# Three edge tiles to a group, rows normalised first and 22 gathers ahead of the branch, in a graph layer with experts

## Chip, cores, metric

The kernel runs on one core of a Trainium2 chip. The metric is device time of one execution in microseconds (us), the median of the runs shown. The core's engines are TensorE (PE, and PEld for its weight loads), VectorE (DVE), ScalarE (ACT), GpSimd (POOL) and SyncE (SP).

## What is computed

3125 nodes of 256 float32 values, 103125 edges sorted by their target node, 8 relations, 8 experts. Three graph layers, linear attention beside them, then a mixture of experts with the two best of eight:

```python
edge_index = jnp.stack([src, dst])
xn = _layernorm(x, axis=-1)
x = x + gnn(xn, weights, roots, biases, edge_index, edge_type) + mix(xn[None], W_qkv, W_out, b_out)[0]
x = x + ffn(_layernorm(x, axis=-1)[None], Wr, br, ln_g, ln_b, W1, b1, W2, b2)[0]

def rgcn_layer(x, W, root, bias, src, dst, seg):          # gnn: three of these; relu, relu, sigmoid
    agg = segment_sum(x[src], seg, num_segments=8 * 3125)  # seg = type * 3125 + dst
    return einsum('rnd,rde->ne', agg.reshape(8, 3125, -1), W) + x @ root + bias
```

In `ffn` each token's softmax over 8 experts gives its two best; each expert scales the normalised row, multiplies by W1 (256x1024), applies an exact GELU and multiplies by W2 (1024x256); the two results are added with their weights.

## The kernel before

**Edges.** The 806 edge tiles of 128 edges are taken in 25 spans of 33 (`SPAN`; the last has 14), one span for each tile of 128 nodes. For each edge tile POOL gathers 128 source rows from DRAM by an indirect DMA (`gather`, L573) into one of 33 slots; DVE builds a one-hot matrix of 16 nodes by 8 relations for 11 tiles at a time (`hot`, L1172); PE multiplies rows by one-hot in two matmuls for the two halves of the 256 columns (L1585), into one of three PSUM banks in turn; DVE adds that bank into a ring of accumulators at the tile's first node (`win_row`, L1202). PE may run two tiles ahead of the adds. A float32 matmul stands as two records in the trace.

**The ring of indices.** 33 slots of indices in three parts of 11. ACT refills a part (`ring`, L668) when PE has finished that part's tiles of the span before, and then POOL issues 11 gathers. POOL can so be up to 33 tiles ahead of PE.

**Beside the tiles.** While span m's tiles run, the node tile of span m-1 is finished: `whole` gives its accumulators free for reading (tile `READY`), PE multiplies them by the relations' weights in six pieces (`PIECES`, tiles 9 to 14, L1472 and L1479), ACT applies the nonlinearity (`POST`), DVE clears the accumulators (`clean`, tile `ZERO`, L1155). In layer 0 the attention's projections run beside the spans, in layer 1 its keys, context and output. All of this is one hand-written order: each engine walks the tiles u = 0 to 32 and does at each u what the constants at the top of the file tie to that u.

**Layer 2.** Here DVE also adds the node's row to the result and normalises it (`x2_node`, `y_node`, `xn2_node`, tiles `X2`, `YN`, `XN2`), PE turns it and multiplies by the router's weights (`YTURN`, `ROUTE`), DVE finds the two experts (`route`, tile `RT`), PE counts who goes where (`dealt`, tile `RT_MM`), DVE makes positions (`route_pos`, `RT_POS`), and POOL scatters the rows. From span 6 DVE picks the two fullest experts for the next span (`pick_slot`, tiles `PICK`), and from span 7 each span also runs two of these slots of 128 rows through their expert. `PLACE` holds the tiles for each slot: PE turns the rows (`turn`), DVE scales them (`scale`, L1114), PE does the hidden layer in two halves (`h0`, `h1`, L1533), ACT the GELU (L744), PE the output (`out`, L1548), DVE the bias (`bias`). The spans 0 to 8 of layer 2 are written out, 9 to 22 are a loop of pairs, 23 and 24 are written out again. After that the other slots and the combination follow.

**The start.** SP loads x in five groups of five node tiles, ACT loads the edges. DVE waits for all edges, prepares indices, windows and one-hot numbers, finds out whether the windows hold for these edges, then takes the statistics of all 25 node tiles, sets the flag, and normalises; SP stores the rows, and when all are stored and the flag is set POOL, ACT, PE and DVE read the flag and branch: the spans above, or a general path that isn't run here.

Of the kernel before, what the change touches and what calls it, by code (L numbers as in the profile page):

```python
# [12 lines left out]
P = 128  # L13
# [25 lines left out]

WN = 16  # L40
# [3 lines left out]
TC = P * REL  # L44


READY, ZERO = 8, 17
SPAN_INV = -(-(1 << 16) // SPAN)
ROWS = (-(-ETILES // P)) * P
assert all((n + SPAN) * SPAN_INV >> 16 == (n + SPAN) // SPAN for n in range(ROWS))  # L50
# [14 lines left out]
EC = -(-ETILES // P)  # L65
FULL_C = EDGES // (P * P)
FULL_R = (EDGES - FULL_C * P * P) // P
REST = EDGES - FULL_C * P * P - FULL_R * P
# [22 lines left out]
LAST_PLACE = (dict(turn=0, scale=1, h0=2, h1=5, out=8, bias=9), dict(turn=-1, scale=-1, h0=-1, h1=-1, out=-1, bias=-1))  # L91
EPS = 1e-5
ARENA = 38300
# [4 lines left out]
def gps_layer(nc, x, src, dst, etype, gw, groots, gbias, wqkv, wout, bout,  # L98
              Wr, br, ln_g, ln_b, W1, b1, W2, b2, out):
    ctx = ExitStack()  # L100
    with ctx:
# [39 lines left out]
        def carve(n):  # L141
# [12 lines left out]
        idx_i = carve(EC * P).bitcast(I32)  # L154
        loc = carve(EC * P)
        code = carve(EC * P)
# [11 lines left out]
        e_src = carve(EC * P).bitcast(I32).rearrange("p (c n) -> p c n", c=EC)  # L168
        e_dst = carve(EC * P).bitcast(I32).rearrange("p (c n) -> p c n", c=EC)
        e_typ = carve(EC * P).bitcast(I32).rearrange("p (c n) -> p c n", c=EC)  # L170
        e_srcf = carve(EC * P).rearrange("p (c n) -> p c n", c=EC)
        e_dstf = carve(EC * P).rearrange("p (c n) -> p c n", c=EC)
        e_code = carve(EC * P).rearrange("p (c n) -> p c n", c=EC)
        e_loc = carve(EC * P).rearrange("p (c n) -> p c n", c=EC)
        e_off = carve(EC * P).rearrange("p (c n) -> p c n", c=EC)
# [90 lines left out]
        EDGE_BANKS = (0, 1, 2)  # L266
        E_HID, E_OUT = 6, 5
# [4 lines left out]
        names = """edge_in gb_in wrel_in mixw_in ffw_in win_out win_in out_st  # L272
            const pads agg_clean src_made edges_made edge_turned edge_back viol_sum flag_set
            var_made sd_made xn_made
            ix_ready hot_ready tile_mm tile_add folded node_ready stage_full agg_zero node_mm hn_made
# [113 lines left out]
        def _(sp):  # L389

            sp.wait_ge(S["pads"], 1)
            for g in range(NG):
                full = min(TG * (g + 1), NT - 1)
                sp.dma_start(xtok[:, TG * g:full, :], x[TG * g * P:full * P, :].rearrange("(t p) d -> p t d", p=P)).then_inc(s_x[g], 16)
            sp.dma_start(xtok[0:LAST, NT - 1, :], x[(NT - 1) * P:N_NODES, :]).then_inc(s_x[NG - 1], 16)
# [12 lines left out]
            sp.wait_ge(S["edge_back"], 6)  # L408
# [134 lines left out]
        def _(pool):  # L543
# [19 lines left out]
            nc.gpsimd.memset(agg_w, 0.0).then_inc(S["agg_clean"], 1)  # L563

            for g in range(NG):
                pool.wait_ge(s_first[g], 16)
            pool.wait_ge(S["flag_set"], 1)
            for l in range(LAYERS):
# [21 lines left out]
                with pool.If(outside < 1):  # L590
                    def span(s):
                        for a, n in chunks_of(s):
                            wait(pool, "ix_ready", CHUNKS * l + CPS * s.m + a + 1)
# [10 lines left out]
                with pool.Else():  # L604
# [6 lines left out]
                    with pool.Fori(0, NT) as t:  # L611
                        first = (NT * l + t) * CHUNKS
                        with pool.Fori(0, CHUNKS // 2 - 1) as p:
# [4 lines left out]
                        if final:  # L618
                            pool.wait_ge(S["zero_st"], 16 * NT)
                            scatter(t, 0)  # L620
                pool.nop(nofuse=True)
# [14 lines left out]
        def _(act):  # L636

            act.wait_ge(S["pads"], 4)
            at0, at1 = FULL_C * P * P, FULL_C * P * P + FULL_R * P
            for a, e in ((src, e_src), (dst, e_dst), (etype, e_typ)):  # L640
                act.dma_start(e[:, 0:FULL_C, :], a[0:at0].rearrange("(c p l) -> p c l", p=P, l=P)).then_inc(S["edge_in"], 16)
                act.dma_start(e[0:FULL_R, FULL_C, :], a[at0:at1].rearrange("(p l) -> p l", l=P)).then_inc(S["edge_in"], 16)
                act.dma_start(e[FULL_R:FULL_R + 1, FULL_C, 0:REST], a[at1:EDGES].rearrange("(p l) -> p l", p=1)).then_inc(S["edge_in"], 16)

            def edge_back(b, o, n0, n1):
                act.wait_ge(S["edge_turned"], b + 1)
                nc.scalar.copy(o[:, n0 * P:n1 * P], bank[b][:, 0:(n1 - n0) * P]).then_inc(S["edge_back"], 1)

            edge_back(0, idx_i, 0, 4)
            edge_back(1, idx_i, 4, EC)  # L650
            act.wait_ge(S["edges_made"], 1)
            act.dma_start(win_dram.rearrange("(c p) -> p c", p=P), e_wini).then_inc(S["win_out"], 16)
            edge_back(2, loc, 0, 4)
            edge_back(3, loc, 4, EC)
            edge_back(4, code, 0, 4)
            edge_back(5, code, 4, EC)

            act.wait_ge(S["var_made"], 1)
# [232 lines left out]
        def _(dve):  # L891
# [61 lines left out]
            for g in range(NG):  # L953
                normed(g)
# [835 lines left out]
```

## Time and profile before

| | |
|---|---|
| median of 3 runs | 3637.98 us (3637.97 to 3639.69) |
| the profiled execution | 3636.02 us, its span 3634.0 us |
| busy of the span: PE, PEld | 2867.2 us, 2517.0 us |
| busy of the span: POOL, DVE, ACT | 2394.2 us, 1845.6 us, 466.6 us |
| mean granted TensorE clock | 0.862 |
| chain that ended last: POOL, issue, PE, DVE | 49%, 21%, 20%, 5% |

Busy shares are means over stages that differ. The chain of work that ended last is followed back from the last instruction; "issue" is time in which the engine waited for nothing that the profile shows. A matmul's end is modelled, so the start of the next instruction tells more than a matmul's duration. In the timeline, a bracket tells how long the engine had been idle and what released it.

### The profile page before, as it was taken

To read this page: it belongs to the slowest core of one execution; us is meant where nothing else is said; L and a number is where in the kernel's file an instruction comes from. 1 tells how busy PE (TensorE), PEld (TensorE's weight loads), DVE (VectorE), ACT (ScalarE), POOL (GpSimd) and SP (SyncE) were. 2 spreads that over 40 slices of the span, in tenths; PEclk is the share of its full clock that TensorE was granted. 3 is DMA by queue.
4 is the path that set the end of the run, shared out by engine and by line. 5 is a ranking of instruction groups with operands and counts; after the bars stand their busy time and mean duration, and the time that the engine had idled before them with its cause. 6 is when DMAs were issued, how large, how long until landed. Compare 5 with 4: busy or idle time off the path is not lost.

```text
span 3634.0 us, 58886 instructions
## 1 busy us (share of the span) xinstructions
PE 2867.2 (79%) x16222; PEld 2517.0 (69%) x16222; DVE 1845.6 (51%) x4417; ACT 466.6 (13%) x1231; POOL 2394.2 (66%) x2536
## 2 busy tenths in 40 slices
PE   2888887788886888888888878888887887888791
PEld 1777776677766677767776657777777777777791
DVE  5555555555545454554545445566655555655212
ACT  0000000000000000000000000012322222222330
POOL 3777777777757777777777757777666565664005
PEclk9888888888888778887888877789999999999895
DMA  5444444444444333333333333346655555655653
GB/s 151 135 133 134 134 135 147 133 134 134 136 128 140 108 108 108 109 108 108 108 109 109 108 103 106 105 136 213 189 174 182 174 175 183 194 168 168 218 180 112
DMA packets 274394, 511.91 MB, mean 141 GB/s; under 512 B 60719, under 2 KB 179208, under 8 KB 274122
## 3 DMA queue, kind: packets, MB, share of 16 engines
q0 software_dynamic: 120864, 330.20, 31.3%
q1 hardware_dynamic: 150000, 178.85, 15.2%
q10 hardware_dynamic: 3386, 1.24, 0.1%
q8 instruction: 53, 0.87, 0.1%
q14 instruction: 91, 0.75, 0.1%
HBM read 453.69 MB, written 56.42 MB: 140 GB/s over the span
## 4 chain that ended last, share of the span: by engine, by line
POOL 49%; issue 21%; PE 20%; DVE 5%; DVEq 3%; DMA 1%; ACT 1%; ACTq 1%; POOLq 0%; SPq 0%
POOL arena L573 47%; PE bank L1585 4%; PE bank L1548 3%; PE bank L1533 3%; PE bank L1479 3%; PE bank L1719 2%; PE bank L1729 2%; DVEq L1188 2%; DVE arena L1202 1%; POOL arena L632 1%; PE bank L1472 1%; ACT arena L744 0%; PE bank L1410 0%; DVE arena L1172 0%; DVE arena L1114 0%
## 5 line engine op out<-in xcount | busy, mean ns | idle before, releaser
L573 POOL DMA_INDIRECT arena<-rows_dram,arena x2418 | 2289.5, 947 | 950.1 <-issue 752.9
L1585 PE MATMUL bank<-arena 128*128 128x128 f32 x9672 | 1702.8, 323 | 507.4 <-DVE arena L1202 284.1
L1585 PEld LDWEIGHTS bank<-arena 128*128 128x128 f32 x9672 | 1498.7, 225 | 708.1 <-DVE arena L1202 353.3
L1202 DVE TENSOR_TENSOR arena<-arena,bank 128x256 f32 x2418 | 1019.2, 422 | 1372.0 <-PE bank L1585 1054.2
L1479 PE MATMUL bank<-arena 128*128 128x256 f32 x2400 | 596.0, 388 | 0.0
L1479 PEld LDWEIGHTS bank<-arena 128*128 128x128 f32 x2400 | 443.1, 197 | 47.4
L1172 DVE TENSOR_TENSOR arena<-bank,arena 128x1408 f32<-128x1408 f32 x222 | 355.5, 1604 | 19.8 <-issue 19.7
L1533 PE MATMUL bank<-arena 128*128 128x128 f32 x1152 | 169.8, 309 | 85.0 <-DVE arena L1114 42.2
L668 ACT COPY arena<-arena 128x11 int32 (+1 forms) x222 | 44.3, 202 | 1416.0 <-PE bank L1585 1399.1
L1533 PEld LDWEIGHTS bank<-arena 128*128 128x128 f32 x1152 | 156.9, 219 | 97.0 <-issue 96.9
L632 POOL DMA_INDIRECT arena<-xs_dram,pos x50 | 48.5, 969 | 169.3 <-DMA xs_dram<-arena 154.4
L1155 DVE MEMSET arena<- 128x2048 f32 x73 | 128.8, 1765 | 44.9 <-issue 21.8
L1548 PE MATMUL bank<-arena 128*128 128x256 f32 x576 | 133.2, 384 | 1.1 <-ACT arena L744 1.1
L585 POOL DMA_INDIRECT xs_dram<-arena x50 | 49.6, 993 | 109.6 <-DVE pending L1082 97.1
L1548 PEld LDWEIGHTS bank<-arena 128*128 128x128 f32 x576 | 107.5, 192 | 16.3 <-issue 1.9
L744 ACT ACT_TABLE_LOAD x53 | 68.0, 1283 | 359.4 <-PE bank L1533 359.4
L1410 PE MATMUL bank<-ident,arena 128*128 128x128 f32 x312 | 77.2, 338 | 33.5 <-issue 24.7
L1472 PE MATMUL bank<-arena 128*128 128x256 f32 x300 | 103.3, 475 | 0.0
L744 ACT ACTIVATE arena<-bank,b1c 128x128 f32<-128x128 f32 x288 | 82.1, 369 | 41.1 <-PE bank L1533 40.4
L1472 PEld LDWEIGHTS bank<-arena 128*128 128x128 f32 x300 | 60.4, 224 | 37.1 <-issue 30.7
L710 ACT ACTIVATE arena<-bank 128x256 f32<-128x256 f32 x50 | 19.3, 385 | 457.1 <-PE bank L1479 457.1
L1719 PEld LDWEIGHTS bank<-arena 128*128 128x128 f32 x640 | 76.8, 197 | 1.1 <-issue 0.3
(201 smaller groups left out, 1274.0 us busy)
## 6 DMA issues: line engine op xcount, KB each, us to landing
arena<-in_L_ffn_W_dram SPq DMA_DIRECT2D x112, 512.0 KB, 4.3
arena<-in_L_ffn_W_dram SPq DMA_DIRECT2D x44, 1024.0 KB, 11.2
arena<-rows_dram,arena POOLq DMA_INDIRECT x2418, 2.8
xs_dram<-zrow SPq DMA_DIRECT2D x25, 1152.0 KB
arena<-xs_dram SPq DMA_DIRECT2D x56, 128.0 KB, 2.3
xs_dram<-arena SPq DMA_DIRECT2D x56, 128.0 KB, 2.4
rows_dram<-arena SPq DMA_DIRECT2D x50, 128.0 KB, 2.0
arena<-in_L_gnn_weights_dram SPq DMA_DIRECT2D x6, 1024.0 KB, 8.8
```

The source lines that it names most:

```text
L573: nc.gpsimd.indirect_dma_start(out=gath[:, slot, :], out_offset=None, in_=rows_dram[l], in_offset=bass.IndirectOffsetOnAxis(ap=idx_ring[:, ...
L632: nc.gpsimd.indirect_dma_start(out=back[b][:, j, :], out_offset=None, in_=xs_dram, in_offset=bass.IndirectOffsetOnAxis(ap=pos[:, g * TG + ...
L744: m = nc.scalar.activation(hTe[:, h * HC // 2 + q, :], bank[E_HID][:, q * P:(q + 1) * P], ACT.Gelu, bias=b1c[:, bass.ds(e, 1), h * HC // 2 ...
L1155: nc.vector.memset(agg[:, :, :, at:at + P], 0.0).then_inc(S["agg_zero"], 1)
L1172: nc.vector.tensor_tensor(onehot[:, CH * half:CH * half + n, :], bank[IOTA_BANK][:, 0:WC].unsqueeze(1).to_broadcast([P, n, WC]), loc[:, ba ...
L1202: nc.vector.tensor_tensor(acc, acc, bank[EDGE_BANKS[u % 3]][:, 0:KD * WC].rearrange("p (k r n) -> p k r n", k=KD, r=REL), ALU.add).then_in ...
L1472: nc.tensor.matmul(o, hT[0 if general else place_of(t, par) // P][:, k * P:(k + 1) * P], wroot[:, k, :], start=False, stop=False)
L1479: m = nc.tensor.matmul(o, agg[:, k, r, at:at + P], wrel[:, k, r * D:(r + 1) * D], start=False, stop=c == CALLS - 1)
L1533: m = nc.tensor.matmul(bank[E_HID][:, q * P:(q + 1) * P], w1e[:, j, (h * HC // 2 + q) * P:(h * HC // 2 + q + 1) * P], xsT[c][:, j, :], sta ...
L1548: m = nc.tensor.matmul(o, hTe[:, q, :], w2e[:, q, :], start=q == 0, stop=q == HC - 1)
L1585: mm = nc.tensor.matmul(bank[EDGE_BANKS[u % 3]][:, k * WC:(k + 1) * WC], gath[:, slot, k * P:(k + 1) * P], onehot[:, slot, :], start=True, ...
L1719: m = nc.tensor.matmul(o, w1s[c][:, k, q * P:(q + 1) * P], xsT[c][:, k, :], start=k == 0, stop=k == KD - 1)
```

## The change

Three edge tiles form a group with one range of 16 nodes. The edge arrays are laid out 384 edges to a row in place of 128, and PE turns them in three parts. A group has one PSUM bank: PE does the first half's matmul of each of its tiles as they come and accumulates, and at the group's last tile it does the second half's matmuls of all three. DVE adds once a group. Steps of DVE that are tied to a tile now run behind the add of that tile's group; the constants of the order are changed (routing, picks, slots, x2 and after). The ring's parts are refilled after whole groups. ACT's `early_gelu` reads its expert number after its wait.

At the start x is loaded first; ACT holds the loads of `dst` and `etype` until the fourth group of x has landed; DVE takes the statistics and normalises group by group, ACT takes five roots in place of one; POOL converts the sources; DVE prepares the edges after that and sets the flag at the end of its preparations. ACT fills the first two parts of the ring, and POOL issues the first 22 gathers of layer 0 before it waits for the flag. The general path skips these gathers too.

The core of the diff:

```diff
+GT = 3
+SG = SPAN // GT
+GROUPS = -(-ETILES // GT)
+AHEAD = 2
-READY, ZERO = 8, 17
+READY, ZERO = 3, 6
-STAGE, LAST_STAGE, POST, TURN, BACK = 4, 11, 19, 23, 26
+STAGE, LAST_STAGE, POST, TURN, BACK = 4, 11, 17, 23, 26
-PREP = dict(bias=1, turn=2, stage=4, qkv=6, qkv_out=9)
+PREP = dict(bias=1, turn=5, stage=6, qkv=8, qkv_out=11)
-X2, YN, XN2, DEV1, DEV2, YBACK, YTURN, ROUTE = 21, 24, 27, 22, 25, 30, 26, 31
+X2, YN, XN2, DEV1, DEV2, YBACK, YTURN, ROUTE = 20, 23, 26, 21, 24, 28, 27, 1
-EC = -(-ETILES // P)
+GE = GT * P
+EC = -(-GROUPS // P)
-RT, RT_MM, RT_POS = 2, 4, 6
-PICK = (9, 12)
-PLACE = (dict(turn=0, scale=1, h0=3, h1=7, out=16, bias=18), dict(turn=17, scale=19, h0=21, h1=24, out=28, bias=30))
+RT, RT_MM, RT_POS = 5, 7, 11
+PICK, LAST_PICK = (14, 17), (13, 13)
+PLACE = (dict(turn=0, scale=2, h0=4, h1=8, out=16, bias=20), dict(turn=17, scale=20, h0=22, h1=25, out=29, bias=32))
...
         @block.gpsimd
+            pool.wait_ge(S["src_in"], 3 * 16)
+            nc.gpsimd.tensor_copy(e_srcf, e_src).then_inc(S["src_made"], 1)
             for g in range(NG):
                 pool.wait_ge(s_first[g], 16)
+            for a in range(AHEAD):
+                pool.wait_ge(S["ix_ready"], a + 1)
+                for j in range(CH):
+                    nc.gpsimd.indirect_dma_start(
+                        out=gath[:, CH * a + j, :], out_offset=None, in_=rows_dram[0],
...
             pool.wait_ge(S["flag_set"], 1)
...
         @block.scalar
             def ring(l, s, a, half, n):
-                wait(act, "tile_mm", ETILES * l + (CH * (q - CPS + 1) if not isinstance(q, int) or q >= CPS else 0))
+                used = -(-CH * (half + 1) // GT)
+                wait(act, "group_mm", GROUPS * l + (SG * (s.m - 1) + used if a < CPS and not is_first(s) else SG * s.m + used if a >= CPS else 0))
             def early_gelu(s, h):
-                e = act.value_load(slot_e[0:1, bass.ds(s, 1)], min_val=0, max_val=EXP - 1)
                 if h == 0:
                     wait(act, "e_out", s)
-                act.wait_ge(S["e_hid"], 2 * s + h + 1)
+                wait_apart(act, "e_hid", 2 * s + h + 1)
+                e = act.value_load(slot_e[0:1, bass.ds(s, 1)], min_val=0, max_val=EXP - 1)
...
         @block.vector
+            spread(0)
+            for g in range(1, NG):
+                spread(g)
+                normed(g - 1)
+            normed(NG - 1)
             dve.wait_ge(S["const"], 1)
-            dve.wait_ge(S["edge_in"], 9 * 16)
-            nc.vector.tensor_copy(e_srcf, e_src).then_inc(S["src_made"], 1)
+            dve.wait_ge(S["edge_in"], 6 * 16)
...
+                        for q in range(groups):
+                            us = range(GT * q, min(GT * (q + 1), tiles))
+                            g = GROUPS * l + SG * s.m + q
+                            if not is_first(s) and q == READY:
+                                whole(l, t, (s.i,) if not s.par else (), g)
+                            if not is_first(s) and q == ZERO:
+                                clean(l, t, place_of(t, s.par))
...
+                            wait(dve, "group_mm", g + 1)
+                            wait(dve, "tile_add", g)
+                            acc = agg[:, :, :, bass.ds(wins[q], WN)]
+                            nc.vector.tensor_tensor(acc, acc, bank[EDGE_BANKS[q % 3]][:, 0:KD * WC].rearrange("p (k r n) -> p k r n", k=KD, r=REL),
+                                                    ALU.add).then_inc(S["tile_add"], 1)
+                            key(us[-1])
+                            for u in us:
+                                beside(u)
+                                a = u // CH
+                                if u % CH == CH - 1 and not is_last(s) and not (is_int(s.m, NSPAN - 2) and a == 2):
                                     hot(s, a + CPS, a, LAST_CHUNK if is_int(s.m, NSPAN - 2) and a == 1 else CH)
...
         @block.tensor
-                                wait(pe, "tile_add", ETILES * l if is_first(s) and u < 3 else n - 2)
-                                for k in range(KD):
-                                    mm = nc.tensor.matmul(bank[EDGE_BANKS[u % 3]][:, k * WC:(k + 1) * WC],
-                                                          gath[:, slot, k * P:(k + 1) * P], onehot[:, slot, :], start=True, stop=True)
-                                mm.then_inc(S["tile_mm"], 1)
+                                q, first, last = u // GT, u % GT == 0, u % GT == GT - 1 or u == tiles_of(s) - 1
+                                if first:
+                                    g = GROUPS * l + SG * s.m + q
+                                    wait(pe, "tile_add", GROUPS * l if is_first(s) and q < 3 else g - 1 if q < 2 else g - 2)
+                                nc.tensor.matmul(bank[EDGE_BANKS[q % 3]][:, 0:WC], gath[:, slot, 0:P], onehot[:, slot, :], start=first, stop=last)
+                                if last:
+                                    for v in range(GT * q, u + 1):
+                                        mm = nc.tensor.matmul(bank[EDGE_BANKS[q % 3]][:, WC:2 * WC], gath[:, v, P:2 * P], onehot[:, v, :],
+                                                              start=v == GT * q, stop=v == u)
+                                    mm.then_inc(S["group_mm"], 1)
```

## Rows read from the trace of the kernel before

**Rows 1.** The page, costliest groups: busy us, mean ns of one | idle before
```profile
L573 POOL DMA_INDIRECT arena<-rows_dram,arena x2418 | 2289.5, 947 | 950.1 <-issue 752.9
```

**Rows 2.** Timeline: start us, us, engine, line, operation; layer 0's first and last gather
```profile
61.68 1.11 POOL L573 DMA_INDIRECT arena<-rows_dram,arena  x1 [54.35 <-ACT arena L668]
...
1069.01 0.95 POOL L573 DMA_INDIRECT arena<-rows_dram,arena  x1 [0.30 <-issue]
```

**Rows 3.** Windows: stretch, us, busy us of PE, PEld, DVE, ACT, POOL; clock, DMA, GB/s
```profile
2126.00:2433.00 307.00, 244.21 (x1207) 212.37 (x1206) 174.24 (x434) 28.34 (x66) 230.48 (x243) 0.75 0.39 112
...
2743.30:2851.50 108.20, 86.65 (x563) 79.05 (x563) 61.41 (x187) 28.19 (x60) 66.14 (x71) 0.94 0.56 177
```

**Rows 4.** Timeline of the start, DVE: first edge operation, statistics, normalised rows
```profile
22.21 0.63 DVE L903 CAST arena<-arena 128x896 f32<-128x896 int32 x1 [22.09 <-DMA arena<-in_edge_type_dram]
...
34.70 8.26 DVE L935 BATCH_NORM_STATS2 stats<-xtok 128x6 f32<-128x256 f32 x25
...
45.60 8.15 DVE L949 TENSOR_SCALAR hT_all<-xtok,mv,rstd 128x256 f32<-128x256 f32 x25
```

**Rows 5.** Chain that ended last, in order of time: last store of rows; POOL's branch
```profile
53.79 5.76 DMA rows_dram<-hT_all
...
1091.64 1.00 POOLq L589
...
1093.78 0.94 POOL arena L573
```

**Rows 6.** DMA issues of the first 62 us: engine, KB each, median us to landing
```profile
xtok<-in_x_dram SPq DMA_DIRECT2D x4, 640.0 KB, 8.9
```

**Rows 7.** Timeline: a gather on POOL and the DVE operation beside it
```profile
75.61 0.95 POOL L573 DMA_INDIRECT arena<-rows_dram,arena  x1 [0.30 <-issue]
...
75.88 0.41 DVE L975 TENSOR_SCALAR arena<-xtok,mv,rstd 128x256 f32<-128x256 f32 x1
```

**Rows 8.** Timeline of PE in one span of layer 2's stretch, 2801 to 2845
```profile
2801.38 0.58 PE L1505 MATMUL bank<-wr_sb,arena 128*128 128x8 f32 x4 [0.74 <-issue]
...
2808.93 3.62 PE L1533 MATMUL bank<-arena 128*128 128x128 f32 x16 [1.51 <-DVE arena L1114]
...
2830.21 3.63 PE L1548 MATMUL bank<-arena 128*128 128x256 f32 x16
...
2833.68 0.61 PE L1585 MATMUL bank<-arena 128*128 128x128 f32 x4
2834.13 0.38 PE L1410 MATMUL bank<-ident,arena 128*128 128x128 f32 x2
...
2837.99 2.02 PE L1533 MATMUL bank<-arena 128*128 128x128 f32 x16 [1.69 <-DVE arena L1114]
...
2842.71 2.02 PE L1533 MATMUL bank<-arena 128*128 128x128 f32 x16 [1.36 <-ACT arena L744]
```

**Rows 9.** Timeline of DVE in the same span
```profile
2808.82 0.16 DVE L1053 COPY arena<-bank 128x8 f32<-128x8 f32 x1
...
2810.33 0.17 DVE L1064 TENSOR_TENSOR arena<-arena 128x8 f32<-128x8 f32 x1
...
2826.44 0.16 DVE L1093 MAX8 arena<-pending 128x8 f32<-128x8 f32 x1
...
2829.19 0.42 DVE L1202 TENSOR_TENSOR arena<-arena,bank 128x256 f32 x1 [0.35 <-DVE pending L1102]
...
2831.89 1.76 DVE L1155 MEMSET arena<- 128x2048 f32 x1 [0.38 <-issue]
...
2836.91 0.73 DVE L1114 TENSOR_SCALAR arena<-bank,gcols,bcols 128x128 f32<-128x128 f32 x2 [0.50 <-issue]
...
2838.52 0.42 DVE L1018 TENSOR_TENSOR xtok<-xtok,arena 128x256 f32 x1
...
2840.04 1.62 DVE L1172 TENSOR_TENSOR arena<-bank,arena 128x1408 f32<-128x1408 f32 x1
```

**Rows 10.** Waits, 2743.3 to 2851.5: who for whom, us in total, times, longest
```profile
PE bank L1585 <- DVE arena L1202: 10.2, 5, 7.0
```

More of the change, by code:

```diff
@@ new lines, in _, with edge_back @@
+            for g in range(NG):
+                act.wait_ge(S["var_made"], g + 1)
+                nc.scalar.activation(rstd[:, TG * g:TG * (g + 1)], mv[:, TG * g:TG * (g + 1), 1], ACT.Sqrt).then_inc(S["sd_made"], 1)
+            def edge_back(n, o, c):
+                act.wait_ge(S["edge_turned"], n + 1)
+                nc.scalar.copy(o[:, c * GE:(c + 1) * GE].rearrange("p (g j) -> p j g", j=GT),
+                               bank[TURNED[n]][:, 0:GE].rearrange("p (j g) -> p j g", j=GT)).then_inc(S["edge_back"], 1)
@@ L655, in _ @@
-            edge_back(4, code, 0, 4)
-            edge_back(5, code, 4, EC)
-            act.wait_ge(S["var_made"], 1)
-            nc.scalar.activation(rstd[:, :], mv[:, :, 1], ACT.Sqrt).then_inc(S["sd_made"], 1)
+            for c in range(EC):
+                edge_back(EC + c, loc, c)
+            for c in range(EC):
+                edge_back(2 * EC + c, code, c)
             act.wait_ge(S["win_out"], 16)
@@ new lines, in span, with beside @@
+                        tiles = tiles_of(s)
+                        groups = -(-tiles // GT)
+                        _, wins = nc.values_load_multi_w_load_instructions(
+                            win_row[0:1, bass.ds(SG * s.m, groups)], engines=(dve.engine,), min_val=0, max_val=RING - 1,
+                            skip_runtime_bounds_check_because="masked when they were made")
+                        def beside(u):
+                            if not is_first(s):
+                                if final and u == X2:
+                                    x2_node(t)
+                                if final and u == YN:
+                                    y_node(t)
+                                if final and u == XN2:
+                                    xn2_node(t, 1 - s.par, t - 1)
+                            if final and not (is_first(s) or is_int(s.m, 1)):
+                                if u == RT:
+                                    route(s.m - 2)
+                                if u == RT_POS:
+                                    route_pos(s.m - 2, s.par, s.m - 3)
+                            if final and picks(s) is not None:
+                                for c in range(2):
+                                    if u == (LAST_PICK if is_last(s) else PICK)[c]:
+                                        pick_slot(2 * picks(s) + c)
+                            if final and early(s) is not None:
+                                for c in range(2):
+                                    if u == places(s)[c]["scale"]:
+                                        early_scale(early(s), c)
+                                    if u == places(s)[c]["bias"]:
+                                        early_bias(early(s), c, early_o)
+                            if l == 0 and u == PREP["bias"]:
+                                bias_in(s.m)
+                            if l == 1 and not is_first(s) and not is_last(s) and u == MIX_ADD:
+                                mix_node(t)
```

211 lines of the change are left out of this document (90 added, 121 removed).

## The prediction

> **What bounds the kernel now.** Read first the page's costliest groups, then the windows by stage, then POOL's timeline, and only then single rows. The largest group is the gather on POOL, 2418 of 947 ns [rows 1]. The timeline shows them at a steady pace: layer 0's first begins at 61.68, its last, the 806th, at 1069.01 [rows 2], so (1069.01 - 61.68)/805 = 1.251 us each with the gap between two, and no hole in a thousand us. Layers 0 and 1 are thus bound by POOL's issue alone. The windows tell the same of the first seven spans of layer 2: 307 us, 43.9 a span [rows 3], which is 33 gathers (41.3) and two scatters of about the same price. The next window is another stage: a pair of spans takes 108.2 us, 54.1 a span, while POOL is busy for 66 of them, PE for 87 and DVE for 61 [rows 3]. No engine is full. Here each span also carries two expert slots, and PE, DVE and ACT hand work to one another; the time is the sum of handovers. This stretch has 17 full spans (7 to 23). The last stage (experts' tail, combine) is not touched.
>
> So the change is worth what it does at two places: the start, which moves the first gather, and the 17 spans of handovers. Elsewhere fewer adds on DVE buy nothing, as POOL's pace stands.
>
> **The start.** Before: DVE waits for all edges until 22.21, prepares them until 34.70, then takes statistics (34.70 to 45.60 with root and reciprocal) and normalises (8.15) [rows 4]; the last store of rows begins at 53.79 and lands 5.76 later [rows 5], and the first gather is at 61.68. After: statistics and normalising come first, a group of five tiles at a time. The first group of rows can't land before some 5 us and took about 9 [rows 6]: start at 5 to 10. DVE's work is 10.9 + 8.15 = 19.0 [rows 4], plus four more sets of small linked steps, about 4 (estimate: four steps of 0.2 to 0.3 each time): it ends at 28 to 33. The last store then lands 4 to 6 later, after which a gather starts: 33 to 39. I take 35, nearer the early end, because the loads now run ahead of two of the three edge lists. The indices are ready in time: POOL casts the sources while it is idle, and ACT's three copies back and two copies into the ring come behind the fifth root and beside the last store. If that cover is missing, each us that ACT is late is a us of the end. Gain 26.7, ends 23 to 29.
>
> Against it stands the branch, which now lies between the 22nd and the 23rd gather. At a layer's start POOL's read of the flag takes 1.00, and the next gather comes at 1093.78, 2.1 after the read began [rows 5]: +2.1, ends 0 and 3. The flag is in time: edges' preparation of 12.5 [rows 4] is 1152/896 as wide, 16, so it is set near 35 - 6 + 16 + 2 = 47 where the 22 gathers end at 35 + 27.5 = 62.5. The slack of 15 also covers DVE's new wait for the copies back, and behind DVE the later first one-hot tiles: the ring holds 33 gathers, so POOL next needs PE at about 78.
>
> The early gathers now run beside DVE's casts and scalings. In the trace a gather begun at 75.61 took 0.95 although DVE ran a 128x256 scaling from 75.88 [rows 7], so I charge nothing. The Trainium skill speaks against this place: "SBUF — State Buffer", section "Who interferes with whom", says that DVE's copies, casts and scalings can hold a port pair that GpSimd needs to write descriptors, and that the loser waits for the whole instruction. By the rule some 3 us would be lost (an estimate: each such pass of the preparation once); the trace does not agree with it at this row.
>
> Net of the start: -26.7 + 2.1 = **-24.6** (ends -29 and -20). It is kept to the end of layer 0, since POOL runs without a hole.
>
> **Layers 0, 1 and the head of layer 2.** 22 of 33 adds of 0.42 go from each span. POOL's pace hides them: 0. A ring part is refilled after 12, 24 or 33 tiles in place of 11, 22, 33; POOL is some 20 gathers away from it: 0, and one tile (1.25) at a span if that slack were gone. At a layer's end the second half of the last group comes after the last gather: +0.2, left out.
>
> **The 17 spans.** PE's matmuls are the same in number: a tile is 0.45 (2833.68 to 2834.13) [rows 8], 0.22 for each half; now the first halves come tile by tile and the three second halves in a burst of 0.67 at the third. What changes is when DVE may begin: a step tied to tile u runs only after the add of u's whole group. I follow each handover in a span, against the plain span around 2802 to 2854.
>
> 1. Start of the span. PE's first hidden layer waits for DVE: last add, bias, one-hot part, window loads, an add, scaling. The same steps remain, with an add less and a burst more: 0. The router's matmuls, which cost 0.74 of idle time and about 0.8 of work ahead of it [rows 8], now stand inside that wait: -1.5.
> 2. Dealt counts (tile 7). The routing steps moved from tile 2 to tile 5. PE ends the group at tile 5, DVE then needs 0.35 to begin, 0.42 to add, 2810.33 + 0.17 - 2808.82 = 1.7 to route [rows 9], 0.3 back; PE has two half tiles (0.45) meanwhile. New idle 2.3. Before, the first hidden layer covered it.
> 3. Second slot's hidden layer (tile 22). Queued on DVE behind tile 17's group are add, second pick, the clearing of a stage, add of tiles 18 to 20, x2, the first slot's bias, and the scaling for which PE waits. From the end of the burst at 17: 0.35 + 0.34; pick 2829.19 - 2826.44 = 2.75; gap 0.3 and memset 1.76; 0.25 + 0.34; x2 2840.04 - 2838.52 = 1.5; bias 0.35; gap 0.55 and scaling 0.73 [rows 9]; 0.35 to PE: 9.6. PE meanwhile has tiles 18 to 22, 2.0 with the burst. Idle 7.6, where it is 1.69 now [rows 8]: +5.9. Before, the pick was at tile 12 and the clearing ran beside the first slot's output matmuls (3.47, 2830.21 to 2833.68) [rows 8, 9]; tile 17 comes behind these, so nothing hides the pick any longer.
> 4. Its second half (tile 25). ACT refills the ring ahead of the activation, and that wait is for tile 23's group: from the end of the hidden matmuls 0.9 for tile 23, 0.55 for wait and copy, then what lies between 2837.99 + 2.02 and 2842.71, 2.7 [rows 8]; less 1.35 of PE's tiles: idle 2.8, now 1.36: +1.4.
> 5. Its output (tile 29) waits for the second root's table load, +0.6; two or three waits for adds of 0.2 go, -0.6. They cancel.
>
> Sum 8.1. One thing may be returned: the span's first hidden layer took 3.62, the next 2.02 for the same matmuls [rows 8], as PE had idled and the granted clock was at the lower of its levels (1.2 against 2.4 GHz); with the router inside the wait it may stay up: -1.6. So **+6.5 a span**. Low end 4.4: all small gaps (about 2) hidden. High end 9.7: the clock returns nothing and drops at the 7.6 of idle too (+1.6). Over 17 spans +110 (75 to 165). POOL is no bound there (43.9 a span). The loop's turns cost the same.
>
> **Sum**, against the profiled execution's 3636.0: 3636.0 - 24.6 + 110 = 3721. That execution lies 2 under the runs' median, which I leave. **Forecast: 3720 us**, slower.
>
> **Rivals.**
> A: the start pays and the stretch stays at 54.1. For it: DVE is released of 22 adds, 13.9 us of in-order time at 0.63 each, and of two of three window loads a span; were DVE's queue the stretch's bound, the new stalls would be paid from that. Against: DVE is busy for 61 of 108 and step 3 hangs on PE's tile 17. 3636.0 - 24.6 = 3611. It decides if the stretch gains or loses under 1 a span.
> B: DVE's adds are the bound and the stretch nears the gathers' pace, say 48 a span: 17 x 6.1 = 104 less, 3507. For it: the waits list PE's edge matmuls behind the adds. Against: in the pair of spans it is 10.2 us in 5 waits, 7.0 of it one wait at the loop's turn, where DVE itself stood still [rows 10]; the adds' own share is 3.2.
> C: nothing measurable: the stretch eats just the start's gain, 1.4 a span: 3636. That the start does not do what it says, the flag coming after the gathers, needs 15 us of lateness; I give it no time of its own.
>
> **How the numbers follow.** Forecast 0.58, A 0.19, B 0.18, C 0.05. A measurement of this kernel can tell about 0.2%, 7 us. Slower by more: 0.59; within: 0.05; faster: 0.36 (A and B without crumbs). The forecast's own range is 3685 to 3780; to hold 8 in 10 the range takes in C, A and the slow edge of B: 3580 to 3780.
>
> **What would show it.** The first gather at 33 to 39 and a hole of about 2 after the 22nd; gathers without holes to the end of layer 0 near 1045; pairs in the stretch at 117 to 128; before the second slot's hidden matmuls an idle time of 7 to 8 released by DVE's scaling, before the dealt counts one of 2. I am wrong if DVE starts tile 17's steps earlier than PE's order allows, or if pairs come below 108.

## The result, and the profile after

| | before | after |
|---|---|---|
| median of 8 runs | 3637.98 us | 3807.12 us (3802.32 to 3814.37) |
| the profiled execution's span | 3634.0 us | 3805.8 us |
| mean granted TensorE clock | 0.862 | 0.840 |

The ratio is 1.0465, 95% interval 1.0454 to 1.0477: slower by 169 us where 82 were forecast, and outside the range. The sign was right; the size was not.

The page of the changed kernel, costliest groups:

```profile
L590 POOL DMA_INDIRECT arena<-rows_dram,arena x2396 | 2269.6, 947 | 916.2 <-issue 752.8
...
L1278 DVE TENSOR_TENSOR arena<-arena,bank 128x256 f32 x807 | 340.5, 422 | 2232.2 <-PE bank L1643 2126.7
...
L1584 PE MATMUL bank<-arena 128*128 128x128 f32 x1152 | 222.0, 372 | 254.9 <-DVE arena L1152 170.4
```

The gather costs what it cost [rows 1] (22 of them stand on a line of their own now). DVE has 807 adds left and is busy for 31% of the span in place of 51%. What has grown is the last row: 255 us of idle time ahead of the experts' hidden matmuls, 170 of it waiting for DVE's scaling. In the kernel before it was 85, with 42 for the scaling:

```profile
L1533 PE MATMUL bank<-arena 128*128 128x128 f32 x1152 | 169.8, 309 | 85.0 <-DVE arena L1114 42.2
```

POOL's timeline, the start and the turn from layer 0 to layer 1:

```profile
37.73 1.16 POOL L581 DMA_INDIRECT arena<-rows_dram,arena  x1 [26.05 <-DMA rows_dram<-hT_all]
...
40.44 1.75 POOL L581 DMA_INDIRECT arena<-rows_dram,arena  x1 [0.30 <-issue]
...
65.00 1.09 POOL L581 DMA_INDIRECT arena<-rows_dram,arena  x1 [0.30 <-issue]
66.39 0.95 POOL L590 DMA_INDIRECT arena<-rows_dram,arena  x1 [0.30 <-issue]
...
1047.47 0.95 POOL L590 DMA_INDIRECT arena<-rows_dram,arena  x1 [0.30 <-issue]
1075.40 0.95 POOL L590 DMA_INDIRECT arena<-rows_dram,arena  x1 [26.98 <-issue]
```

The first gather comes 23.95 us earlier [rows 2]. Between the 22nd and the 23rd, where the branch lies, there is the same 0.30 as everywhere. But layer 0's gathers take 1009.74 in place of 1007.33, and from the last to layer 1's first there are 27.93 in place of 24.77 [rows 2, 5]. At layer 2's first gather 18.7 us are left of the gain (first the changed kernel, then the kernel before):

```profile
2110.10 0.94 POOL L590 DMA_INDIRECT arena<-rows_dram,arena  x1 [27.48 <-ACT arena L701]
```

```profile
2128.79 0.94 POOL L573 DMA_INDIRECT arena<-rows_dram,arena  x1 [27.76 <-ACT arena L668]
```

The window over one pair of spans of the stretch, from a first slot's hidden layer to the next but one:

```profile
2737.40:2867.90 130.50, 92.22 (x565) 85.56 (x565) 43.00 (x143) 26.12 (x58) 66.99 (x71) 0.87 0.47 149
```

The pair takes 130.5 us where it took 108.2 [rows 3]; PE is busy for 92 of them, in part at the lower clock (0.87 against 0.94).

One span there, PE's timeline:

```profile
3002.61 0.36 PE L1564 MATMUL bank<-arena,tri 128*128 128x8 f32 x2 [1.86 <-DVE arena L1102]
...
3023.52 0.38 PE L1461 MATMUL bank<-ident,arena 128*128 128x128 f32 x2
...
3025.08 0.61 PE L1639 MATMUL bank<-arena 128*128 128x128 f32 x4
3033.09 3.75 PE L1584 MATMUL bank<-arena 128*128 128x128 f32 x16 [7.40 <-DVE arena L1152]
...
3041.90 3.75 PE L1584 MATMUL bank<-arena 128*128 128x128 f32 x16 [3.20 <-ACT arena L777]
```

DVE's, just ahead of and in the 7.4 us for which PE waits:

```profile
3023.83 0.42 DVE L1278 TENSOR_TENSOR arena<-arena,bank 128x256 f32 x1 [3.79 <-PE bank L1643]
3024.16 0.16 DVE L1131 MAX8 arena<-pending 128x8 f32<-128x8 f32 x1
...
3027.09 1.76 DVE L1193 MEMSET arena<- 128x2048 f32 x1 [0.56 <-DVE pending L1140]
...
3029.49 0.42 DVE L1056 TENSOR_TENSOR xtok<-xtok,arena 128x256 f32 x1
...
3031.03 0.42 DVE L1162 TENSOR_TENSOR arena<-bank,arena 128x256 f32<-128x256 f32 x1
3032.01 0.73 DVE L1152 TENSOR_SCALAR arena<-bank,gcols,bcols 128x128 f32<-128x128 f32 x2 [0.55 <-issue]
```

And ACT's ahead of the second half:

```profile
3038.40 0.20 ACT L701 COPY arena<-arena 128x11 int32 x1 [7.18 <-PE bank L1643]
3039.32 1.28 ACT L777 ACT_TABLE_LOAD   x1 [0.72 <-issue]
3040.62 1.14 ACT L777 ACTIVATE arena<-bank,b1c 128x128 f32<-128x128 f32 x4
```

The three stalls of the forecast are all there, in their places and with their releasers: 1.86 ahead of the dealt counts (2.3 forecast), 7.40 (7.6) and 3.20 (2.8). From the end of tile 17's burst (3023.52, where the next matmul starts) to the hidden layer are 9.57 us (9.6 forecast). What the forecast lacked is in the durations: both halves of the second slot take 3.75 where both took 2.02 [rows 8]. The granted clock of the first of them, then of the same matmuls in the kernel before (the columns of rows 3):

```profile
3033.10:3036.60 3.50, 3.50 (x16) 3.50 (x17) 0.00 (x0) 0.00 (x0) 0.00 (x0) 0.50 0.40 111
```

```profile
2837.99:2840.00 2.01, 2.01 (x18) 2.01 (x19) 1.49 (x5) 0.00 (x0) 0.00 (x0) 1.00 0.85 284
```

0.50 is 1.2 GHz, 1.00 is 2.4 GHz. To place the loss, the span is cut at the starts of its four hidden halves on PE's timeline (A first slot, B second slot); means of 17 spans, in us:

| | A1 to A2 | A2 to B1 | B1 to B2 | B2 to next A1 | sum |
|---|---|---|---|---|---|
| before | 5.98 | 22.47 | 4.73 | 19.60 | 52.78 |
| after | 7.72 | 27.96 | 8.75 | 19.22 | 63.64 |
| difference | +1.74 | +5.49 | +4.02 | -0.38 | +10.87 |
| forecast | +0.7 | +5.9 | +1.4 | -1.5 | +6.5 |

(The forecast's returned clock, -1.6, stands in the first column beside its +2.3.) 17 x 10.87 = 185; with -18.7 at the start these are 166 of the 171.8 us by which the profiled execution is longer. Of the rest, 3.1 lie between layer 2's first gather and the first hidden half (at 2426.75, before 2442.34) and 2.6 behind the stretch; what causes them was not tried.

### The profile page after: what moved, and what is told of

Same layout as the page of the kernel before. It is cut to its first block, busy times and chain, and to the rows that moved or that the text cites. A ratio compares the mean times of both kernels' runs of the same rounds, so it can differ in the third digit from the quotient of the medians.

```text
span 3805.8 us, 51045 instructions
## 1 busy us (share of the span) xinstructions
PE 2902.5 (76%) x16228; PEld 2552.9 (67%) x16228; DVE 1180.2 (31%) x2813; ACT 447.2 (12%) x1220; POOL 2398.3 (63%) x2537
## 4 chain that ended last, share of the span: by engine, by line
POOL 46%; PE 25%; issue 20%; DVE 4%; DVEq 2%; DMA 1%; ACT 1%; ACTq 1%; POOLq 0%; SPq 0%
POOL arena L590 44%; PE bank L1584 6%; PE bank L1530 4%; PE bank L1599 3%; PE bank L1643 3%; PE bank L1639 2%; PE bank L1777 2%; PE bank L1787 2%; POOL arena L655 1%; ACT arena L777 1%; DVE arena L1193 1%; PE bank L1523 1%; DVEq L1228 1%; PE bank L1521 0%; DMA arena<-rows_dram,arena 0%
## 5 line engine op out<-in xcount | busy, mean ns | idle before, releaser
L1639 PE MATMUL bank<-arena 128*128 128x128 f32 x4836 | 1078.7, 330 | 446.7 <-DMA arena<-rows_dram,arena 398.2
L1639 PEld LDWEIGHTS bank<-arena 128*128 128x128 f32 x4836 | 851.3, 222 | 648.1 <-DMA arena<-rows_dram,arena 488.4
L1278 DVE TENSOR_TENSOR arena<-arena,bank 128x256 f32 x807 | 340.5, 422 | 2232.2 <-PE bank L1643 2126.7
L1643 PE MATMUL bank<-arena 128*128 128x128 f32 x4836 | 799.5, 310 | 0.0
L1643 PEld LDWEIGHTS bank<-arena 128*128 128x128 f32 x4836 | 732.9, 227 | 0.0
L1530 PEld LDWEIGHTS bank<-arena 128*128 128x128 f32 x2400 | 445.5, 198 | 49.4 <-issue 0.7
L1584 PE MATMUL bank<-arena 128*128 128x128 f32 x1152 | 222.0, 372 | 254.9 <-DVE arena L1152 170.4
L1584 PEld LDWEIGHTS bank<-arena 128*128 128x128 f32 x1152 | 209.3, 281 | 264.0 <-issue 264.0
L1599 PEld LDWEIGHTS bank<-arena 128*128 128x128 f32 x576 | 107.5, 192 | 23.9 <-issue 9.4
L1523 PEld LDWEIGHTS bank<-arena 128*128 128x128 f32 x300 | 61.8, 228 | 38.1 <-issue 31.3
L1777 PEld LDWEIGHTS bank<-arena 128*128 128x128 f32 x640 | 76.2, 196 | 1.1 <-issue 0.3
```

The lines of the kernel that those rows point to most:

```text
L1278: nc.vector.tensor_tensor(acc, acc, bank[EDGE_BANKS[q % 3]][:, 0:KD * WC].rearrange("p (k r n) -> p k r n", k=KD, r=REL), ALU.add).then_in ...
L1523: nc.tensor.matmul(o, hT[0 if general else place_of(t, par) // P][:, k * P:(k + 1) * P], wroot[:, k, :], start=False, stop=False)
L1530: m = nc.tensor.matmul(o, agg[:, k, r, at:at + P], wrel[:, k, r * D:(r + 1) * D], start=False, stop=c == CALLS - 1)
L1584: m = nc.tensor.matmul(bank[E_HID][:, q * P:(q + 1) * P], w1e[:, j, (h * HC // 2 + q) * P:(h * HC // 2 + q + 1) * P], xsT[c][:, j, :], sta ...
L1599: m = nc.tensor.matmul(o, hTe[:, q, :], w2e[:, q, :], start=q == 0, stop=q == HC - 1)
L1639: nc.tensor.matmul(bank[EDGE_BANKS[q % 3]][:, 0:WC], gath[:, slot, 0:P], onehot[:, slot, :], start=first, stop=last)
```

## The experiments

All times are medians; the kernel before took 3637.5 to 3639.1 us beside them. The table gives the same four pieces of a span for each.

| kernel | us | against after | A1-A2 | A2-B1 | B1-B2 | B2-A1 | sum |
|---|---|---|---|---|---|---|---|
| after | 3807.1 | | 7.72 | 27.96 | 8.75 | 19.22 | 63.64 |
| e1 | 3615.2 | -191.9 | 6.09 | 22.44 | 4.73 | 19.41 | 52.67 |
| e2 | 3756.6 | -50.5 | 8.28 | 25.49 | 8.48 | 19.04 | 61.30 |
| e3 | 3765.3 | -41.8 | 8.14 | 27.90 | 6.50 | 18.59 | 61.13 |
| e4 | 3705.7 | -101.4 | 7.94 | 23.53 | 7.35 | 19.12 | 57.94 |
| e5 | 3749.2 | -57.9 | 4.97 | 27.99 | 8.56 | 19.11 | 60.62 |
| e6 | 3768.2 | -39.0 | 7.81 | 28.21 | 7.09 | 18.32 | 61.44 |
| e7 | 3621.3 | -185.9 | 5.42 | 23.11 | 6.23 | 18.41 | 53.18 |
| e9 | 3598.2 | -208.9 | 5.21 | 22.15 | 4.73 | 19.72 | 51.82 |
| e10 | 3592.2 | -214.9 | 4.90 | 22.96 | 5.36 | 18.28 | 51.50 |

**e1, the start alone.** The kernel before with x first, the five roots, the sources on POOL and the 22 gathers:

```diff
+            for a in range(AHEAD):
+                pool.wait_ge(S["ix_ready"], a + 1)
+                for j in range(CH):
+                    nc.gpsimd.indirect_dma_start(
...
+            spread(0)
+            for g in range(1, NG):
+                spread(g)
+                normed(g - 1)
+            normed(NG - 1)
...
-            dve.wait_ge(S["edge_in"], 9 * 16)
...
+            dve.wait_ge(S["edge_in"], 6 * 16)
```

> The kernel before with the start part of the change alone: x first, rows normalised ahead of the edges' preparation, 22 gathers ahead of the branch; no groups of three. Theory (the parts add up; the start gave -18.7 us at layer 2's first gather in the changed kernel, of which +3.2 came from work at layer 0's end that only the groups move and +2.4 from layer 0's gathers): 3638 - 20 to -24, so 3614 to 3618, with pairs in the stretch at 107 to 109 us as before. Rival 1 (the start's gain is lost at layer 0's end or in the stretch, as order in time is reset there): 3630 to 3638. Rival 2 (the start itself also slows the stretch, by the data's place in SBUF or the edges' new layout): pairs above 112 us, over 3650.

3615.2 us, ratio 0.9943 (0.9926 to 0.9960): the theory. Spans are as before, so the whole loss of 192 us comes with the groups and the order that goes with them. (The start is not quite that of the changed kernel: the edges keep their old layout, and the first gather comes at 41.02.) One part of the expectation fell: from layer 0's last gather to layer 1's first there are 27.07 us here too (1048.17 to 1075.24), without groups. PE's timeline of e1 at the last span's projections, then that of the kernel before:

```profile
1043.24 2.77 PE L1451 MATMUL bank<-arena 128*128 128x128 f32 x12
1045.80 2.72 PE L1609 MATMUL bank<-arena 128*128 128x128 f32 x12
```

```profile
1063.60 1.50 PE L1427 MATMUL bank<-arena 128*128 128x128 f32 x12
```

The same twelve records take 2.77 in place of 1.50, and the granted clock there is 0.50 in place of 1.00 (windows 1043.3 to 1045.8 and 1063.6 to 1064.9). So the longer end comes with a lower clock, with or without groups. That the clock is its cause is not shown: e9, whose layer 0 is the same, has 2.71 for these records and yet 25.64 us.

**e2, the second pick at tile 14.**

```diff
-PICK, LAST_PICK = (14, 17), (13, 13)
+PICK, LAST_PICK = (14, 14), (13, 13)
```

> The changed kernel with one number altered: the second slot's pick at tile 14, beside the first slot's output matmuls, in place of tile 17. Theory (PE stands idle ahead of the second slot's hidden layer for the chain pick, memset, add, x2, bias, scaling on DVE that begins with tile 17's group): one pick of 2.75 us leaves that chain, the idle time falls from 7.4 to about 4.7, and the time by 2.75 x 17 = 47 us, more (up to 80) if the hidden layer's clock stays up: 3725 to 3762. Rival (the stretch is bound by something else, POOL's pace or PE's own work, and this idle time only shows it): within 7 us of the changed kernel, 3800 to 3814.

3756.6, as the theory had it: one pick of 2.75 less in the chain, and A2 to B1 is 2.47 shorter. DVE's chain does set that wait.

**e3, the same waits with PE kept at work.**

```diff
                 if h == 0:
                     pe.wait_ge(s_w1e, 16 * KD * (s + 1))
+                    if c == 1:
+                        wait_apart(pe, "e_act", 2 * s)
+                        for _ in range(28):
+                            nc.tensor.matmul(bank[E_HID][:, 0:P], ident[:, :], ones[:, :], start=True, stop=True)
                     wait(pe, "e_back", s + 1)
```

> The changed kernel with 28 more matmuls of 128 columns on PE, of the identity by ones, whose result is overwritten, in the idle time ahead of the second slot's hidden layer: DVE's chain is as long as before, and only the granted clock can differ. Theory (half of the stretch's excess over the forecast is the clock, which falls at the 7.4 us of idle time and stays at the lower level for both halves of the second slot's hidden layer and the tiles between, 8.85 us a span where the kernel before took 4.7): the hidden layer's 16 matmuls take 2.0 in place of 3.75, and the time falls by 2 to 4 us a span, 35 to 70 us: 3737 to 3772. Rival (the segment is long for its waits, not the clock): within 10 us, 3797 to 3817; slower if the added matmuls don't fit into the idle time: up to 3840.

3765.3: theory. PE's timeline of e3, and its window at the hidden half:

```profile
2995.96 6.42 PE L1583 MATMUL bank<-ones,ident 128*128 128x128 f32 x56
3003.32 2.02 PE L1588 MATMUL bank<-arena 128*128 128x128 f32 x16 [0.94 <-DVE arena L1152]
...
3009.88 2.02 PE L1588 MATMUL bank<-arena 128*128 128x128 f32 x16 [3.20 <-ACT arena L777]
```

```profile
3003.30:3005.30 2.00, 1.98 (x18) 2.00 (x19) 0.00 (x0) 0.00 (x0) 0.00 (x0) 1.00 0.49 131
```

A2 to B1 is as long as before the edit (27.90 and 27.96), so DVE is not helped; ACT's wait of 3.20 is there unchanged. Only the clock differs: 1.00 in place of 0.50, both halves of this span 2.02 in place of 3.75, and the mean of B1 to B2 is 2.25 shorter. Work that nobody uses makes the kernel 42 us faster.

**e4, the chain shortened.** e2's edit, the clearing a group earlier, and the slot's scaling and bias moved ahead of x2 at their tile:

```diff
-READY, ZERO = 3, 6
+READY, ZERO = 3, 5
...
+                            if final and early(s) is not None:
+                                for c in range(2):
+                                    if u == places(s)[c]["scale"]:
+                                        early_scale(early(s), c)
+                                    if u == places(s)[c]["bias"]:
+                                        early_bias(early(s), c, early_o)
                             if not is_first(s):
                                 if final and u == X2:
...
```

> The changed kernel with DVE's chain ahead of the second slot's hidden layer shortened: both picks at tile 14, the accumulators cleared one group earlier (group 5 in place of 6), and at the same tile the slot's scaling and bias ahead of x2. The work is the same, only its order on DVE differs. Theory (this chain is the main cause): from tile 17's burst there remain adds, bias and scaling, PE's idle time there falls from 7.4 to 1 to 2, the clock stays up, and the time falls by 6 to 10 us a span, 100 to 170: 3637 to 3707. Rival (each shortening only uncovers the next wait, or the adds of whole groups are what holds PE): the idle time falls but as much appears ahead of the second half or of the output; less than 50 us, above 3757.

3705.7, at the weak edge of the theory. PE's timeline of e4:

```profile
2848.69 2.02 PE L1584 MATMUL bank<-arena 128*128 128x128 f32 x16 [2.43 <-DVE arena L1152]
...
2855.25 3.49 PE L1584 MATMUL bank<-arena 128*128 128x128 f32 x16 [3.20 <-ACT arena L777]
```

The wait falls to 2.4, not to 1 to 2, and the rival has a share: ACT's 3.20 stays, and the clock now falls there, so that B1 to B2 keeps 2.6 of its 4.0.

**e5, the counts two tiles later.**

```diff
-RT, RT_MM, RT_POS = 5, 7, 11
+RT, RT_MM, RT_POS = 5, 9, 11
```

> The changed kernel with one number altered: PE's dealt counts at tile 9, behind the first slot's second hidden half, in place of tile 7. Theory (step 2: 1.86 us of idle time a span stands ahead of the counts, and the hidden half behind it starts at the lower clock): the half waits for the GELU alone, idle 0.7 to 0.9 in place of 1.86, so 1.0 to 1.9 us a span: 17 to 32 us less, 3775 to 3790. Rival (the wait moves whole to the GELU or to the tiles behind it): within 7 us of the changed kernel, 3800 to 3814.

3749.2: 57.9 less, twice what the theory had. PE's timeline of e5 at the first slot:

```profile
3038.37 0.83 PE L1643 MATMUL bank<-arena 128*128 128x128 f32 x6
3039.04 1.95 PE L1584 MATMUL bank<-arena 128*128 128x128 f32 x16
...
3042.74 0.28 PE L1564 MATMUL bank<-arena,tri 128*128 128x8 f32 x2
```

Neither the half nor the counts wait any longer; the tiles in between cover the GELU, where I had expected 0.7 to 0.9 of idle time. The second half takes 2.00 on average in place of 2.41. The profiled executions lie 55 us apart, of which 17 x 3.02 = 51 are in the spans; where the other 4 are stays open.

**e6, the ring's refill behind the GELU.**

```diff
                                             early_gelu(2 * early(s) + c, h)
+                                if u == places(s)[1]["h0"]:
+                                    ring(l, s, 1 + CPS, 1, LAST_CHUNK if is_int(s.m, NSPAN - 2) else CH)
...
-                                if not (is_int(s.m, NSPAN - 2) and a == 2):
+                                if not (is_int(s.m, NSPAN - 2) and a == 2) and not (final and early(s) is not None and a == 1):
```

> The changed kernel with ACT's refill of the second ring part placed behind the second slot's first GELU (tile 22) in place of ahead of it (tile 21), in the spans with slots. Theory (step 4: the GELU waits on ACT behind a refill that waits for the group of tiles 21 to 23): idle time ahead of the second hidden half falls from 3.2 to about 2, 0.9 to 1.3 us a span and up to 1.7 more if the clock then stays up for that half: 15 to 50 us less, 3757 to 3792. Rival (the table load and the GELU alone are that long, the refill stood beside PE's work): within 7 us, 3800 to 3814. If POOL lacked the slack for a refill some 3 us later, slower: above 3814.

3768.2, within the theory's range. The mean wait ahead of the second half falls from 3.10 to 1.50 and the half itself from 3.37 to 2.20; POOL does not mind the later refill.

**e7, all of it, and layer 0's projections back.** The edits of e4, e5 and e6 and

```diff
-PREP = dict(bias=1, turn=5, stage=6, qkv=8, qkv_out=11)
+PREP = dict(bias=1, turn=4, stage=5, qkv=6, qkv_out=9)
```

> The changed kernel with all reorderings together: both picks at tile 14, clearing one group earlier, second slot's scaling and bias ahead of x2, counts at tile 9, the refill behind the GELU, and layer 0's projections back at tile 6. No work is left out. Theory (handovers of the order cost the time, not the groups as such): e4's 3706 less 17 x (1.0 to 1.9 for the counts + 0.9 to 1.3 for the refill), less 3 to 5 at layer 0's end, less up to 30 for the clock: 3617 to 3670. Rival 1 (the stretch has a floor of its own with groups, adds that come three tiles late): no better than 3690. Rival 2 (with the handovers repaired the fewer adds show, as the change would have it): below the kernel with the start alone, under 3610.

3621.3, ratio to before 0.9947 (0.9931 to 0.9964): the theory. Alone the edits of e4, e5 and e6 bring 101.4, 57.9 and 39.0, 198.3 in all; together, with the projections, 185.9. So the order of steps cost the time, and groups of three are no floor. But they are no gain either: e1, with an add for each tile, is at 3615.2.

**e8, the projections back alone.** The edit of `PREP` above, one execution.

> The changed kernel with layer 0's projections of x at tile 6 again in place of 8 (their turning and staging one tile earlier), and nothing else; read by the trace. Theory (the 3.2 us that layer 0's end grew by are this work, now behind the last gather's landing): last gather of layer 0 to first of layer 1 falls from 27.9 to 24.8 to 25.5 us; the gathers' length 1009.7 back to about 1007.5 if the same work delays them. Rival (the end is longer for the second half's burst and the add of a whole group): stays within 0.5 of 27.9.

From the last gather of layer 0 (1046.62) to layer 1's first (1071.99) are 25.37 us, inside the theory's range; the layer's gathers take 1008.9 in place of 1009.7, less of a return than expected. The time, 3803.8 us, lies among the runs of the changed kernel (3802.3 to 3814.4). That the edit did it is not shown: e2, e3, e5 and e6 leave layer 0 as it is and have 25.9 to 26.1 us there (and 1009.1 to 1012.5 for the gathers), so some 2 of the 2.6 us come back without it. In those four the projections take 1.50 us. PE's timeline of the changed kernel, then of e2:

```profile
1045.81 2.48 PE L1478 MATMUL bank<-arena 128*128 128x128 f32 x12
```

```profile
1044.47 1.50 PE L1478 MATMUL bank<-arena 128*128 128x128 f32 x12
```

In e8 itself they take 2.57, two tiles earlier. So some 2 of the 3.2 us by which the changed kernel's end is longer come and go without an edit; the clock is the likely cause.

**e9 and e10, filled waits on the two better kernels.** Ahead of the wait for the scaling, 5 unused matmuls for the first slot in e1, 8 for either slot in e7:

```diff
                     pe.wait_ge(s_w1e, 16 * KD * (s + 1))
+                    wait_apart(pe, "e_act", 2 * s)
+                    for _ in range(8 if c == 0 else 8):
+                        nc.tensor.matmul(bank[E_HID][:, 0:P], ident[:, :], ones[:, :], start=True, stop=True)
                     wait(pe, "e_back", s + 1)
```

> The kernel before with the start part alone (as e1), and 5 matmuls of 128 columns whose result is overwritten on PE ahead of its wait for the first slot's scaling; looked for is a version below both kernels. Theory (the first slot's hidden layer takes 3.08 us on average and the second's 2.01 for the same matmuls, since the clock falls in the idle time ahead): about 1 us a span, 17 us less than e1: 3595 to 3605. Rival (the clock falls for an earlier reason, waits at the loop's turn, or the added matmuls stand in the way where the wait is 1.2 us): 3610 to 3635.

> The repaired kernel (as e7) with 8 such matmuls of 128 columns ahead of the wait for either slot's scaling, 1.8 us of work where PE is idle for 2.4 to 7.9 and for 2.6. Theory (e7 still pays half clock in the hidden layers: 2.72, 2.74 and 2.44 us where 2.0 is the time at the full clock): 0.7 + 0.7 a span and up to 0.5 more in the tiles behind, 24 to 33 us less than e7: 3588 to 3597, the fastest. Rival (8 matmuls are too few to keep the clock over 7.9 us at the loop's turn and too many in the plain span): within 10 us of 3621.

e9: 3598.2, ratio 0.9892 (0.9875 to 0.9908). e10: 3592.2, ratio 0.9877 (0.9861 to 0.9894). Both as the theories had it, 17 and 29 us below e1 and e7; all four runs of e10 (3591.9 to 3596.5) lie below the four of e9 (3598.0 to 3599.9), but 6 us is within the 7 that the prediction took as what can be told, so which is faster stays open. PE's timeline of e10:

```profile
3015.12 1.95 PE L1584 MATMUL bank<-ones,ident 128*128 128x128 f32 x16
3017.50 2.02 PE L1589 MATMUL bank<-arena 128*128 128x128 f32 x16 [0.43 <-DVE arena L1154]
```

## Why the prediction was right in sign and wrong in size

- **Start (-24.6 forecast).** The first gather at 37.73 lies inside 33 to 39, with 35 taken: 23.95 gained in place of 26.7. The hole of 2.1 for the branch did not come; 0.30 is the usual gap. "It is kept to the end of layer 0, since POOL runs without a hole" held for holes, not for durations: 15 gathers of layer 0 took over 1.0 us, before 6, worth 2.2 of the 2.4 that the layer grew. The layer's end, "+0.2, left out", cost 3.2 in this trace, with the projections at half clock; in e2, e3, e5 and e6, with the same layer 0 and the projections at the full clock, it cost 1.1 to 1.3. Left: -18.7 here, -19.0 to -24.5 in those four.
- **The port rule.** The Trainium skill, "SBUF — State Buffer", section "Who interferes with whom", was weighed at some 3 us and charged with nothing, on a row in which the gather had begun 0.27 us ahead of DVE's operation [rows 7] and so was not the one to wait. The traces agree with it where DVE had begun first: one early gather took 1.75 in place of 0.95 (40.44), behind an operation of DVE on 1152 elements begun at 40.01, and in e5 and e10 the first two took 2.33 and 1.68 (2.34 and 1.68). The long gathers of layer 0 are of this kind too (last section). So the term put at nothing cost 0.8 at the start and most of the layer's 2.2.
- **Rivals A and B.** A's start paid (e1), but the stretch did not stay. B, a span of 48 with fewer adds, is refuted by e7: with the handovers repaired, a span with a third of the adds takes 53.18, in e1 with all of them 52.67. DVE's adds were not the bound.
- **Step 2 (+2.3).** 1.86 measured in every span, and e5 shows it in its place; 0.4 less idle time than forecast.
- **Step 3 (+5.9).** 5.49 measured; the chain of 9.6 came out at 9.57, its rows are those forecast, and e2 and e4 take out its parts at their price. The heart of the forecast held.
- **The step that failed** is the clock's term in "Sum 8.1. One thing may be returned ... -1.6. So +6.5 a span". It credited a clock that stays up at one hidden layer, and kept the opposite, a clock that falls at the 7.6 of idle time, for the high end only, at 1.6 and for one hidden half. In the runs it fell there in each of the 17 spans (B1 takes 3.74 on average) and mostly stayed down for the tiles behind and the other half (B2 3.37): e3 takes out the clock alone and brings 41.8 us, about half of the 87 by which the forecast was short. B1 to B2 has +4.02 where step 4 had +1.4, though its idle time (3.20, forecast 2.8) was nearly right. The first slot's return came in part: A1 takes 2.80 on average, before 3.26, -0.5 in place of -1.6. It is 2.02 in nine spans and 3.50 to 3.76 in the other eight, six of which begin at the loop's turn, where PE is idle for 7.3 to 8.0 us ahead of A1. And behind the wait for the counts A2 takes 2.41 in place of 2.02.
- **Step 1 (router, -1.5).** B2 to A1 was 0.38 shorter in place of 1.5. In e6 and e7, where the second half's wait is shorter and its matmuls run faster, it is 1.28 and 1.19 shorter: the credit was there, and the slower second half, which this piece holds (3.37 in place of 2.02), ate it. This too belongs to the clock.

The Trainium skill, "TensorE: Matmul & The Clock Gate", section "HAM oscillation — how this bites in real kernels", tells of this pattern: waits between short pieces of matmuls bring the clock down again each time, so that its price is paid for every piece and not once. There the waits are for a DMA; here they are for DVE and ACT, and the trace agrees (0.50 in the window after 7.4 us of idle time, 1.00 in e3 with the wait filled).

## What to carry to other kernels

Where engines hand work to one another, a new wait on PE is to be priced at its idle time and at the slower matmuls behind it: here 7.4 us of waiting cost 2.5 us more in the work that followed. Steps that move behind a coarser event should be followed one by one in the queue of the engine that does them: a handful of moves in the order (a pick, a clearing, a scaling, the counts, a refill, the projections) gave back 186 of the 192 us. And fewer instructions on an engine that is not the bound buy nothing: with 807 adds on DVE in place of 2418 a span took 53.18 us (e7), with all of them 52.67 (e1).

## What was not expected of the hardware

28 matmuls whose result nobody reads made the kernel 41.8 us faster (e3), and 8 of them, 1.95 us of work in a wait that is there anyway, kept the hidden layer at 2.02 us in the plain span of e10. At the end of layer 0 the same twelve records of projections took 1.50 us in the kernel before and 2.77 in e1, where only the start had been changed, a thousand us earlier; they took 2.48 in the changed kernel and 1.50 in e2, e3, e5 and e6, which differ from it only in layer 2. What set the clock's level there was not tried.

And the long gathers meet something. Of the 15 in the changed kernel's layer 0 that took over 1.0 us, all but the very first began 0.06 to 0.43 us behind the start of an operation of DVE, 12 of them behind the addition of a bias to a node tile, and ended 0.81 to 0.82 behind that operation's end; in the kernel before these were 5 of 6. One of the 12:

```profile
500.71 0.43 DVE L1016 TENSOR_TENSOR xtok<-xtok,arena 128x256 f32 x1
500.86 1.09 POOL L590 DMA_INDIRECT arena<-rows_dram,arena  x1 [0.30 <-issue]
```

It counts which of the two began first. In the changed kernel the very first gather (37.73) came 0.01 us ahead of an operation on 1152 elements and took 1.16; in e5 it came 0.06 behind it:

```profile
37.76 1.36 DVE L969 SCALAR_TENSOR_TENSOR arena<-arena 128x1152 f32<-128x1152 int32 x1
37.82 2.33 POOL L581 DMA_INDIRECT arena<-rows_dram,arena  x1 [26.30 <-DMA rows_dram<-hT_all]
```

The times fit a gather that waits for the operation; no run moved one of them to test it.
